# Pieces of the fill work laid evenly over the head steps of a transformer decoder layer, with transposes in the scores' banks

## The chip, the cores and the metric

The program runs on one core of one Trainium2 chip. The time is the device time of one launch in microseconds (us), the median of three runs. A TensorE instruction is a matmul or a transpose; VectorE, ScalarE and GpSimd work beside it, and SyncE (SP) only issues DMAs.

## The reference, cut to what matters

One post-norm decoder layer over x of 16 batches x 256 rows x 512, all in fp32:

```
x = LN(x + attn(x))            # LN(y) = layernorm, q,k,v of 16 heads of 32, causal, out @ wo, + x
x = LN(x + xattn(ctx, ctx, x)) # per-head 32x32 projections, key mask, softmax(e/sqrt(512)), @ Wo.T + bo
x = LN(x + ffn(x))             # router softmax over 8 experts; each takes its 512 best rows of 4096:
                               # gelu(x@W1+b1)@W2+b2, times the route value, added back
```

The first two lines are the attention phase of the kernel, the third its expert phase. The change touches the attention phase alone.

## The kernel before, in words

**Loop.** `attention_phase` is software-pipelined over batches. Iteration i (i = -1 to 17; 3 to 14 in a hardware loop) has two halves of 16 steps p = 0 to 15, one step for each head. The self half is the self attention of batch i, the cross half is the cross attention of batch i-1. Each engine has its own stream written out by hand in this order, and streams meet only at semaphores.

**A head** h goes through: `scores` on TensorE at step h-2 (two steps ahead) into one of three PSUM banks `scp`; `row_max` on VectorE; `exponentiate` on ScalarE (two halves, each with a row sum) into `pr`; `transpose_probs` on TensorE at step h into one of two banks `ptp`; `copy_probs` to `pt` at step h+1, on ScalarE for odd self heads and every fourth cross head, on VectorE else. `scores` waits until the exponential three heads back has read its bank. After each four heads come `weigh` (probabilities times v), `widen` on GpSimd and `spread_sums` (the inverse sums turned onto the partitions), and `normalize`.

**Fills.** Between a step's transposes and the next step's scores TensorE does other work of the layer in whole units, into two PSUM banks `fp` that alternate. Self half: kx0, kx1 (cross keys, p 0, 1), x1t0, x1t1 (x1 transposed, p 2, 3), wox0, wox1 (cross output projection of the batch before, p 7, 8), vx0, vx1 (context transposed, p 9, 10), x2t0, x2t1, logit (router, p 13 to 15). Cross half: yt0, yt1 (the next batch's normalized rows transposed, p 0, 1), q0, q1, k0, k1 (p 4 to 7), wo0, wo1 (self output projection, p 9, 10), v0, v1 (p 12, 14). Each result is taken out by ScalarE or VectorE, q and k as a high and a low part (`high_part` on ScalarE, then `low_part` on VectorE). Steps 2 to 6 and 11, 12 of the self half have hardly any fill.

**Stacking.** A head's 32 rows of q and k, high and low, must lie in fixed groups of 32 partitions. SP's `stack` does this by DMA from SBUF to SBUF: 16 copies of 128 KB for q and then 16 for k, each from 32 partitions to 32 partitions. For the self half of batch i+1 it waits for q0 and q1, issues q's 16, waits for k0 and k1, and issues k's 16; the first `scores` of the next self half, at cross step 14, waits for all 32. The same is done for the cross half during the self half (first k, then q; `scores` at self step 14). GpSimd writes y's split into the same `xt` buffers from which the cross q's are copied, so it waits for the cross stacking.

Of the kernel before, what the change touches and what calls it, by code (L numbers as in the profile page):

```python
# [27 lines left out]
H = 16  # L28
# [31 lines left out]
def parts(i):  # L60
# [9 lines left out]
FILLS = [(n, p, k % 2, how) for k, (n, p, how) in enumerate([  # L70
    ("kx0", "prep", "split"), ("kx1", "prep", "split"),
    ("x1t0", "prep", "split"), ("x1t1", "prep", "split"),
    ("wox0", "post", "sum"), ("wox1", "post", "sum"),
    ("vx0", "prep", "whole"), ("vx1", "prep", "whole"),
    ("x2t0", "post", "whole"), ("x2t1", "post", "whole"),
    ("logit", "post", "whole"),
    ("yt0", "qkv", "whole"), ("yt1", "qkv", "whole"),
    ("q0", "qkv", "split"), ("q1", "qkv", "split"),
    ("k0", "qkv", "split"), ("k1", "qkv", "split"),
    ("wo0", "wo", "sum"), ("wo1", "wo", "sum"),  # L80
    ("v0", "qkv", "whole"), ("v1", "qkv", "whole"),
])]
# [49 lines left out]

def wait(eng, sem, n):

    if not isinstance(n, int) or n > 0:
        eng.wait_ge(sem, n)
# [11 lines left out]
def attention_phase(nc, io, x2_dram, acc_dram, logit_dram):  # L148
    ctx = ExitStack()
    with ctx:  # L150
# [22 lines left out]
        qs = {k: sb(f"qs_{k}", [P, H, T], F32R) for k in ("self", "cross")}  # L173
        ks = {k: sb(f"ks_{k}", [P, H, T], F32R) for k in ("self", "cross")}
# [28 lines left out]
        scp = [ctx.enter_context(nc.psum_tensor(f"scores{k}", [P, 512], F32)) for k in range(3)]  # L203
        ptp = [ctx.enter_context(nc.psum_tensor(f"probsT{k}", [P, 512], F32)) for k in range(2)]
        orp = ctx.enter_context(nc.psum_tensor("outT", [P, 512], F32))
        fp = [ctx.enter_context(nc.psum_tensor(f"fill{k}", [P, 512], F32)) for k in range(2)]
# [25 lines left out]
        copied = [sem(f"copied{p}") for p in range(2)]  # L232
# [7 lines left out]
        full = [sem(f"fill_full{k}") for k in range(2)]  # L240
        emptied = [sem(f"fill_emptied{k}") for k in range(2)]
# [20 lines left out]
        fused_wox = [scp[2], ptp[0], ptp[1], orp]  # L262
# [9 lines left out]

        def turn(kind, h):

            return (h + (kind == "cross")) % 3

        def turn_before(i, kind, h):

            n = heads_before(i, kind)
            if h >= 3 or (kind == "cross" and at(i, kind, -1)):  # L280
                return n + h - 2
            return n + (-1, 0, -2)[h] if at(i, kind, -1) else n

        def on_act(kind, h):

            return h % 4 == 1 if kind == "cross" else h % 2 == 1

        def score_bank(kind, h):
            return scp[turn(kind, h)]
# [23 lines left out]
        def _(sp):  # L313
# [76 lines left out]
        def _(pe):  # L390
# [4 lines left out]
            def scores(i, kind, h):  # L395
                n = heads_before(i, kind)
                s = score_bank(kind, h)
# [5 lines left out]
                wait(pe, exped, turn_before(i, kind, h))  # L403
# [3 lines left out]
                for t in range(TT):  # L407
                    last = nc.tensor.matmul(s[:, t * T:(t + 1) * T], qs[kind][:, h, t * P:(t + 1) * P], ks[kind][:, h, :],  # L408
# [7 lines left out]
            def transpose_probs(i, kind, h):  # L416
                n = heads_before(i, kind)
                pe.wait_ge(exped, n + h + 1)
                wait(pe, copied[h % 2], heads_before(i, kind, 2) + h // 2)
                for k in range(TT):  # L420
                    for t in range(TT):
# [3 lines left out]
                        last = nc.tensor.transpose(ptp[h % 2][:, col:col + P],  # L425
# [3 lines left out]
            def weigh(i, kind, g):  # L429
# [4 lines left out]
                n = heads_before(i, kind, 2) + HG // 2 * (g + 1)  # L434
                for half_copied in copied:
                    pe.wait_ge(half_copied, n)
# [17 lines left out]
            def fill_bank(i, name):  # L454

                k, n = fill(i, name)
                wait(pe, emptied[k], n)
                return fp[k], full[k]

            def out_projection(i, name, kind, t):  # L460
                w = wo[kind]
                ps, is_full = fill_bank(i, name)
                for c in range(C):
                    last = nc.tensor.matmul(ps[:, :], ot[kind][:, c, t * P:(t + 1) * P], w[:, c, :], start=c == 0, stop=c == C - 1)  # L464
                last.then_inc(is_full, 1)
# [18 lines left out]
            def projection(i, name, w, k):  # L484

                ps, is_full = fill_bank(i, name)
                for m in range(2):
                    o = (2 * k + m) * P
                    for c in range(C):
                        for n, (a, x) in enumerate(((0, 0), (0, 1), (1, 0))):  # L490
                            last = nc.tensor.matmul(ps[:, m * T:(m + 1) * T], w[a][:, c, o:o + P], xt[x][:, c, :],
                                                    start=m == 0 and c == 0 and n == 0, stop=c == C - 1 and n == 2,
                                                    skip_group_check=True)
                last.then_inc(is_full, 1)

            def fuse_cross():

                for n in range(3):
                    last = nc.tensor.transpose(scp[0][:, n * P:(n + 1) * P], bdraw[:, n, :], ident[:])
                last.then_inc(turned, 1)  # L500
                pe.wait_ge(turned_sb, 1)
                nc.tensor.matmul(scp[1][:, 0:P], bdturn[:, 1, :], bdturn[:, 0, :], start=True, stop=True).then_inc(fused, 1)
# [4 lines left out]
            def fill_first(i, p):  # L507
                have = parts(i)
                if p == 0 and isinstance(i, int) and i == 1:
                    pe.wait_ge(wsplit, 5)  # L510
# [4 lines left out]
                if p in (2, 3) and have["prep"]:  # L515
                    if p == 2:
                        pe.wait_ge(done["x1"], i * TT)
                    transpose_chunks(i, f"x1t{p - 2}", x1, p - 2)
# [1097 lines left out]
```

## Time and profile before

| | |
|---|---|
| median of three runs | 2336.21 us (2332.59 to 2341.34) |
| the profiled execution | 2335.0 us, of which span 2333.3 us |
| mean granted TensorE clock | 0.955 |
| TensorE busy | 2038.2 us (87%) |
| VectorE, ScalarE, GpSimd busy | 1248.4, 1084.9, 376.1 us |

The attention phase is the first 1468 us or so of the span: TensorE's first router transpose of the expert phase (line 1151) starts at 1467.68 us. Clock is TensorE's granted clock as a share of full speed: 1.00 is 2.4 GHz, 0.50 is 1.2 GHz. Busy shares are sums over stages with different limits, so the rows further below are taken inside the attention phase. In a timeline row the numbers are the start and the length in us; "x8" is a count of instructions, and "[0.72 <-ACT pr L754]" says that the engine was idle 0.72 us before and what ended that. The modelled end of a matmul overlaps the next one's start, so that a piece's length in TensorE's order is read from start to start.

### The profile page before, as it was taken

The numbers are of one execution on the slowest core, as the hardware profiler recorded it, in microseconds if no ns is written. First come the engines' busy times: TensorE is split into PE (matmuls) and PEld (weight loads), VectorE is DVE, ScalarE is ACT, GpSimd is POOL, SyncE is SP. The second block draws the span as 40 slices with busy tenths as digits, with TensorE's granted clock in tenths as the row PEclk, the third lists the DMA queues.
The fourth block names the chain that finished last, engine by engine and source line by source line (L and its number), as shares of the span: only waits on it lengthen the run. The fifth ranks groups of instructions, "written<-read, shape, count | busy, mean of one in ns | idle before, by whom it ended". The sixth has DMA issues, their size and how long they took to land. (4 is left out here: it accounts for less than half of the span.)

```text
span 2333.3 us, 42178 instructions
## 1 busy us (share of the span) xinstructions
PE 2038.2 (87%) x13311; PEld 1523.3 (65%) x13311; DVE 1248.4 (54%) x2790; ACT 1084.9 (46%) x3081; POOL 376.1 (16%) x476
## 2 busy tenths in 40 slices
PE   3769989989989999998998986159999999999996
PEld 3546666666765665666666654048787887887884
DVE  1355555566556556556556564654544435444466
ACT  2345564565555555556456543013444434434442
POOL 1111121211111111112121110010101101101033
PEclk9889999999999999999999998569999999999998
DMA  5354555546456456455554632213324423243274
GB/s 159 81 143 110 150 130 131 136 122 148 118 133 160 106 139 154 108 146 144 123 142 122 139 90 68 81 73 109 98 88 130 148 90 119 83 140 121 90 242 177
DMA packets 202249, 290.98 MB, mean 125 GB/s; under 512 B 22088, under 2 KB 159688, under 8 KB 193608
## 3 DMA queue, kind: packets, MB, share of 16 engines
q1 hardware_dynamic: 194952, 272.32, 42.6%
q0 software_dynamic: 7232, 17.83, 2.9%
q8 instruction: 36, 0.59, 0.1%
q14 instruction: 29, 0.24, 0.0%
HBM read 122.16 MB, written 33.69 MB: 67 GB/s over the span
## 5 line engine op out<-in xcount | busy, mean ns | idle before, releaser
L754 ACT ACTIVATE pr<-scores,nmax 128x256 f32<-128x256 f32 (+1 forms) x1024 | 449.8, 451 | 162.6 <-DVE nmax L610 93.6
L425 PE MATMUL probsT<-ident,pr 128*128 128x128 f32 x1792 | 291.8, 280 | 103.1 <-ACT pr L754 101.4
L618 DVE COPY pt<-probsT 128x512 f32<-128x512 f32 (+1 forms) x320 | 201.8, 631 | 185.4 <-PE outT L442 170.2
L425 PEld LDWEIGHTS probsT<-ident,pr 128*128 128x128 f32 x1792 | 199.1, 141 | 134.1 <-ACT pr L754 96.4
L1477 ACT ACTIVATE h<-h,b1t 128x512 f32<-128x512 f32 x128 | 88.1, 688 | 402.8 <-PE h L1224 401.0
L1364 DVE TENSOR_TENSOR h_lo<-h,h_hi 128x512 fp32r<-128x512 f32 x128 | 88.7, 693 | 331.1 <-ACT h_hi L1481 331.1
L606 DVE TENSOR_REDUCE nmax<-scores 128x2 f32<-128x512 f32 x256 | 174.4, 681 | 73.3 <-PE scores L408 73.0
L754 ACT ACTIVATION_READ_ACCUMULATOR pr<-scores,nmax 128x1 f32 x1024 | 211.5, 207 | 0.0
L1194 PE MATMUL y<-w_hi,h_hi 128*128 128x512 f32 x512 | 205.6, 402 | 0.5
L1224 PE MATMUL h<-fxt_hi,w_hi 128*128 128x512 f32 x512 | 200.9, 392 | 1.4 <-DVE fxt_lo L1353 1.4
L1224 PE MATMUL h<-fxt_lo,w_hi 128*128 128x512 f32 x512 | 199.9, 391 | 0.0
L1224 PE MATMUL h<-fxt_hi,w_lo 128*128 128x512 f32 x512 | 199.9, 390 | 0.0
L1194 PE MATMUL y<-w_hi,h_lo 128*128 128x512 f32 x512 | 199.8, 390 | 0.0
L1194 PE MATMUL y<-w_lo,h_hi 128*128 128x512 f32 x512 | 199.5, 390 | 0.0
L886 POOL COPY rspread<-rinv 128x256 f32<-128x256 f32 x128 | 53.4, 417 | 864.5 <-DVE rinv L622 864.5
L408 PE MATMUL scores<-ks_self,qs_self 128*128 128x256 f32 x512 | 133.5, 342 | 21.4 <-DMA ks_self<-kp_lo 21.2
L408 PE MATMUL scores<-ks_cross,qs_cross 128*128 128x256 f32 x512 | 152.0, 378 | 0.0
L763 ACT COPY pt<-probsT 128x384 f32<-128x384 f32 (+1 forms) x192 | 99.8, 520 | 80.4 <-PE probsT L425 80.3
L464 PE MATMUL fill<-wox,ot_cross 128*128 128x512 f32 x256 | 129.0, 653 | 1.3 <-DVE ot_cross L628 0.9
L563 PE MATMUL fill<-wv,xtf 128*128 128x512 f32 x256 | 120.2, 614 | 0.0
L1522 POOL DMA_INDIRECT xin<-x_rows,nidx x32 | 42.8, 1337 | 464.8 <-DVE nrv L1332 457.5
L408 PEld LDWEIGHTS scores<-ks_self,qs_self 128*128 128x128 f32 x512 | 79.8, 191 | 54.6 <-issue 39.8
(228 smaller groups left out, 4248.3 us busy)
## 6 DMA issues: line engine op xcount, KB each, us to landing
w1raw<-in_w SPq DMA_DIRECT2D x32, 1024.0 KB, 5.4
w2raw<-in_w SPq DMA_DIRECT2D x32, 1024.0 KB, 4.9
qs_self<-qp_hi SPq DMA_DIRECT2D x128, 128.0 KB, 2.5
qs_self<-qp_lo SPq DMA_DIRECT2D x128, 128.0 KB, 2.5
ks_self<-kp_hi SPq DMA_DIRECT2D x128, 128.0 KB, 2.6
ks_self<-kp_lo SPq DMA_DIRECT2D x128, 128.0 KB, 2.8
ks_cross<-kp_hi SPq DMA_DIRECT2D x128, 128.0 KB, 2.6
ks_cross<-kp_lo SPq DMA_DIRECT2D x128, 128.0 KB, 2.7
```

Source lines behind the costliest of these rows:

```text
L408: last = nc.tensor.matmul(s[:, t * T:(t + 1) * T], qs[kind][:, h, t * P:(t + 1) * P], ks[kind][:, h, :], start=kind == "self" and t == 0, ...
L425: last = nc.tensor.transpose(ptp[h % 2][:, col:col + P], pr[h % 2][:, t * T + k * P:t * T + (k + 1) * P], ident[:])
L464: last = nc.tensor.matmul(ps[:, :], ot[kind][:, c, t * P:(t + 1) * P], w[:, c, :], start=c == 0, stop=c == C - 1)
L563: last = nc.tensor.matmul(ps[:, :], xtf[:, c, t * P:(t + 1) * P], wv[:, c, :], start=c == 0, stop=c == C - 1)
L606: last = nc.vector.tensor_reduce(nmax[:, h, :], s[:, :].rearrange("p (t k) -> p t k", t=TT), AX.X, ALU.max, negate=True)
L618: nc.vector.tensor_copy(pt[h % HG][:, 0:w], ptp[h % 2][:, 0:w]).then_inc(copied[h % 2], 1)
L754: last = nc.scalar.activation(pr[h % 2][:, t * T:t * T + w], score_bank(kind, h)[:, t * T:t * T + w], ACT.Exp, bias=nmax[:, h, t:t + 1], a ...
L763: nc.scalar.copy(pt[h % HG][:, 0:w], ptp[1][:, 0:w]).then_inc(copied[1], 1)
L1194: last = nc.tensor.matmul(yp[s][:, :], hp[k][a][:, s * P:(s + 1) * P], w2[g % 2][x][:, m, :], start=f == 0 and n == 0, stop=f == FC - 1 an ...
L1224: last = nc.tensor.matmul(hps[k][:, :], w1[g % 2][a][:, c, m * P:(m + 1) * P], xt[x][:, c, :], start=c == 0 and n == 0, stop=c == C - 1 an ...
L1364: nc.vector.tensor_tensor(hp[f % 2][1][:], h[:, :], hp[f % 2][0][:].bitcast(F32), ALU.subtract).then_inc(h_split, 1)
L1477: nc.scalar.activation(h[:, :], hps[f % 2][:, :], ACT.Gelu_apprx_tanh, bias=b1t[:, e, f:f + 1]).then_inc(gelu, 1)
```

## The change

- Every fill is cut into pieces (a quarter of a q or k projection, one 128-row chunk of an output or value projection, half of the logits), and the pieces are spread over nearly all 32 steps.
- The y chain (yt0, yt1, v0) moves from the cross half to self steps 9 to 14; `v1` runs from cross step 15 to self step 3 of the next iteration; wo0, wo1 move to cross steps 11 to 15; q0 is at cross steps 1 to 3, q1 at 4 to 6, k0 at 6 to 8, k1 at 9 and 10.
- Scores and transposes of a head share one bank of four (`hb`), so `scores` of head h waits for the copy of head h-4 in place of an exponential; the bank won is a third fill bank.
- `x2t` goes into the `qp` high buffer in place of `xtf`.
- `qs` and `ks` are laid out as [partition, group, chunk, row], so that one copy of `stack` writes 4 KB in a row per partition where it wrote four rows of 1 KB. Number, bytes, partitions and order of the copies stay.
- On GpSimd: y's split and the root for x2 come between the widenings of the self half, `x1res` after them, the root for x1 in the next iteration, the context's split ahead of the third cross widening.

```diff
-FILLS = [(n, p, k % 2, how) for k, (n, p, how) in enumerate([
+FILLS = [
+    ("kx0", "prep", 0, "split"), ("kx1", "prep", 1, "split"),
+    ("x1t0", "prep", 0, "split"), ("x1t1", "prep", 1, "split"),
+    ("wox0", "post", 2, "sum"), ("wox1", "post", 1, "sum"),
...
-        qs = {k: sb(f"qs_{k}", [P, H, T], F32R) for k in ("self", "cross")}
-        ks = {k: sb(f"ks_{k}", [P, H, T], F32R) for k in ("self", "cross")}
+        qs = {k: sb(f"qs_{k}", [P, HG, C, T], F32R) for k in ("self", "cross")}
+        ks = {k: sb(f"ks_{k}", [P, HG, C, T], F32R) for k in ("self", "cross")}
...
-                                dst[HD * j:HD * (j + 1), :, :].rearrange("p (c g) q -> p c g q", g=HG)[:, :, g, :].bitcast(F32),
+                                dst[HD * j:HD * (j + 1), g, :, :].bitcast(F32),
...
-                wait(pe, exped, turn_before(i, kind, h))
+                four_back = (i, kind, h - HG) if h >= HG else at(i, kind, h - HG)
+                if four_back:
+                    act = on_act(*four_back[1:])
+                    pe.wait_ge(copied[act], copies_by(act, *four_back))
...
+                if p in (1, 2, 3) and has_use(i - 1, "v1"):
+                    value_projection(i - 1, 1, (p,))
...
+                    if p in (5, 6, 7):
+                        out_projection(i, "wox0", "cross", 0, ((0,), (1,), (2, 3))[p - 5])
+                    if p in (8, 9, 10):
+                        out_projection(i, "wox1", "cross", 1, ((0,), (1,), (2, 3))[p - 8])
+                if p in (9, 11) and have["qkv"]:
...
+                    transpose_chunks(i, f"yt{(p - 9) // 2}", xln, (p - 9) // 2)
+                if p in (11, 12, 13, 14) and have["qkv"]:
+                    value_projection(i, 0, (p - 11,))
+                if p in (13, 14) and have["prep"]:
+                    context_rows(i, p - 13)
...
+                    if p in (1, 2, 3):
+                        projection(i, "q0", ((0, 1), (2,), (3,))[p - 1])
+                    if p in (4, 5, 6):
+                        projection(i, "q1", ((0,), (1, 2), (3,))[p - 4])
+                    if p in (6, 7, 8):
+                        projection(i, "k0", ((0,), (1, 2), (3,))[p - 6])
+                    if p in (9, 10):
+                        projection(i, "k1", ((0, 1), (2, 3))[p - 9])
...
+                    if p in (11, 12, 13):
+                        out_projection(i, "wo0", "self", 0, ((0, 1), (2,), (3,))[p - 11])
+                    if p in (13, 14, 15):
+                        out_projection(i, "wo1", "self", 1, ((0,), (1, 2), (3,))[p - 13])
+                if p == 15 and have["qkv"]:
+                    value_projection(i, 1, (0,))
...
+                if p in (4, 7) and have["qkv"]:
+                    low_pair(i, "q", (p - 4) // 3, qp)
+                if p in (9, 11) and have["qkv"]:
+                    low_pair(i, "k", (p - 9) // 2, kp)
...
+                if have["qkv"]:
+                    split_y(i, 0)
+                if have["self"]:
+                    widen(i, "self", 2)
+                if have["post"]:
+                    ln_root("x2", i - 2)
+                if have["qkv"]:
+                    split_y(i, 1)
+                if have["self"]:
+                    widen(i, "self", 3)
```

## Rows read from the trace of the kernel before

**Rows 1.** The head of the page: span and number of instructions.

```profile
span 2333.3 us, 42178 instructions
```

**Rows 2.** Windows: width, busy of PE, PEld, DVE, ACT, POOL; clock, DMA share, GB/s.

```profile
1087.97:1171.41 83.44, 76.79 (x566) 55.05 (x564) 49.90 (x117) 47.00 (x168) 15.64 (x22) 1.00 0.54 135
...
242.21:1337.91 1095.70, 1010.29 (x7334) 721.08 (x7334) 645.71 (x1503) 610.61 (x2171) 202.66 (x285) 0.99 0.54 133
```

**Rows 3.** TensorE's waits, 242.21 to 1337.91 us: total, times, longest.

```profile
PE probsT L425 <- ACT pr L754: 83.2, 103, 1.4
```

**Rows 4.** Timeline of GpSimd: x1res in iteration 2.

```profile
242.21 2.50 POOL L907 TENSOR_TENSOR x1res<-x,bo 128x512 f32<-128x512 f32 x2 [8.03 <-DVE x L667]
```

**Rows 5.** Timeline of TensorE, late cross half of one iteration.

```profile
707.91 3.60 PE L464 MATMUL fill<-wo,ot_self 128*128 128x512 f32 x8
711.35 0.38 PE L405 MATMUL scores<-maskb,identb 128*128 128x512 bf16 x1
...
712.24 0.38 PE L405 MATMUL scores<-maskb,identb 128*128 128x512 bf16 x1
...
716.66 1.07 PE L442 MATMUL outT<-pt,v_cross 128*32 128x256 f32 x16
717.66 0.39 PE L405 MATMUL scores<-maskb,identb 128*128 128x512 bf16 x1
```

**Rows 6.** Timelines of TensorE and VectorE: first instruction after k1; k1's low part.

```profile
700.48 0.39 PE L405 MATMUL scores<-maskb,identb 128*128 128x512 bf16 x1
...
701.29 0.69 DVE L643 TENSOR_TENSOR kp_lo<-fill,kp_hi 128x512 fp32r<-128x512 f32 x1 [1.74 <-ACT kp_hi L773]
```

**Rows 7.** Timeline of SP: self k stacking (first iteration, then later), one plain load.

```profile
56.96 5.14 SPq L339 DMA_DIRECT2D ks_self<-kp_lo  x8
...
705.97 5.13 SPq L339 DMA_DIRECT2D ks_self<-kp_hi  x8
711.15 5.16 SPq L339 DMA_DIRECT2D ks_self<-kp_lo  x8
...
726.44 0.38 SPq L352 DMA_DIRECT2D xln<-in_x  x1
```

**Rows 8.** Timeline of TensorE: the first scores of all, after the first stacking.

```profile
64.28 0.77 PE L408 MATMUL scores<-ks_self,qs_self 128*128 128x256 f32 x2 [10.55 <-DMA ks_self<-kp_lo]
```

**Rows 9.** Windows in a stacking and in the weight loads; the latter's packets.

```profile
743.00:752.00 9.00, 9.00 (x60) 5.48 (x58) 3.46 (x9) 1.96 (x7) 1.15 (x1) 1.00 0.87 198
6.00:9.00 3.00, 0.00 (x0) 0.00 (x0) 0.00 (x0) 0.00 (x0) 0.00 (x0) 1.00 1.00 327
DMA packets 945, 0.98 MB, mean 327 GB/s; under 512 B 23, under 2 KB 940, under 8 KB 940
```

**Rows 10.** Windows around TensorE's wait for the first cross stacking (158.6 to 165.5).

```profile
162.00:165.50 3.50, 0.00 (x0) 0.00 (x0) 0.00 (x0) 0.00 (x0) 0.00 (x0) 0.50 0.92 215
165.50:168.70 3.20, 3.19 (x13) 2.87 (x14) 1.77 (x4) 1.69 (x8) 0.00 (x0) 0.50 0.69 270
```

**Rows 11.** Timeline of TensorE, middle of a self half.

```profile
745.09 3.60 PE L464 MATMUL fill<-wox,ot_cross 128*128 128x512 f32 x8
748.62 0.86 PE L442 MATMUL outT<-pt,v_self 128*32 128x256 f32 x16
749.41 0.50 PE L408 MATMUL scores<-ks_self,qs_self 128*128 128x256 f32 x2
...
750.21 0.60 PE L529 MATMUL fill<-ident,ctxt 128*128 128x128 f32 x4
750.57 0.48 PE L408 MATMUL scores<-ks_self,qs_self 128*128 128x256 f32 x2
```

**Rows 12.** Timelines of GpSimd (half of y's split) and VectorE (x2 normalized).

```profile
679.63 0.62 POOL L919 CAST xt_hi<-xtf 128x512 fp32r<-128x512 f32 x1 [4.19 <-ACT xtf L824]
680.39 1.28 POOL L921 TENSOR_TENSOR xt_lo<-xtf,xt_hi 128x512 fp32r<-128x512 f32 x1
...
755.02 1.03 DVE L638 TENSOR_SCALAR x<-x,mv_x,rstd_x 128x512 f32<-128x512 f32 x2
```

More of the change, by code:

```diff
@@ L130, in heads_before, with on_act, copies_by @@
     return i * (2 * H // per) - (H // per if kind == "self" else 0)
+def on_act(kind, h):
+    return h % 4 == 1 if kind == "cross" else h % 2 == 1
+def copies_by(act, i, kind, h):
+    if isinstance(i, int):
+        slots = {k: sum(parts(j)[k] for j in range(FIRST, i)) for k in ("self", "cross")}
+        slots["self"] += kind == "cross" and parts(i)["self"]
+    else:
+        slots = {"self": i + (kind == "cross"), "cross": i - 1}
+    each = {k: sum(on_act(k, j) == act for j in range(H)) for k in slots}
+    return (slots["self"] * each["self"] + slots["cross"] * each["cross"]
+            + sum(on_act(kind, j) == act for j in range(h + 1)))
 def wait(eng, sem, n):
@@ L238, in attention_phase @@
         normed = sem("normed")
[L240 to L241 removed]
+        full = [sem(f"fill_full{k}") for k in range(3)]
+        emptied = [sem(f"fill_emptied{k}") for k in range(3)]
         high_out = sem("high_out")
@@ L555, in fill_second @@
-                if p in (9, 10) and have["wo"]:
-                    if p == 9:
-                        pe.wait_ge(normed, heads_before(i, "self", HG) + G)
-                    out_projection(i, f"wo{p - 9}", "self", p - 9)
-                if p in (12, 14) and have["qkv"]:
-                    t = (p - 12) // 2
-                    ps, is_full = fill_bank(i, f"v{t}")
-                    for c in range(C):
-                        last = nc.tensor.matmul(ps[:, :], xtf[:, c, t * P:(t + 1) * P], wv[:, c, :],
-                                                start=c == 0, stop=c == C - 1)
-                    last.then_inc(is_full, 1)
@@ L703, in slot @@
+                if p == 15 and have["wo"]:
+                    was_emptied(dve, i, "wo0")
+                    ln_stats("x1", x1, i, 0)
             def slot(i, kind, filler):
@@ L834, in fill_second @@
-                if p == 9 and isinstance(i, int) and i == FIRST:
-                    fuse_cross()
-                if p in (13, 15):
-                    t = (p - 13) // 2
-                    if t == 0 and have["self"]:
-                        act.wait_ge(weighted, heads_before(i, "self", HG) + G)
-                    whole(i, f"v{t}", v["self"][:, t, :], bank(f"v{t}")[:, :])
+                if p in (14, 15) and have["prep"]:
+                    if p == 14:
+                        wait(act, weighted, heads_before(i, "self", HG))
+                    whole(i, f"vx{p - 14}", v["cross"][:, p - 14, :], bank(f"vx{p - 14}")[:, :])
@@ new lines, in fill_second @@
+            def fill_second(i, p):
+                have = parts(i)
+                if p == 0 and have["post"]:
+                    whole(i, "x2t0", pair(x2t, 0), pair_bank("x2t0"))
+                if p == 1 and have["qkv"]:
+                    if have["self"]:
+                        act.wait_ge(weighted, heads_before(i, "self", HG) + G)
+                    whole(i, "v0", v["self"][:, 0, :], bank("v0")[:, :])
+                if p == 2 and have["post"]:
+                    whole(i, "x2t1", pair(x2t, 1), pair_bank("x2t1"))
+                if p == 4 and have["post"]:
+                    wait(act, stored_logits, 16 * (i - 2))
+                    filled(act, i, "logit")
+                    nc.scalar.activation(logits, bank("logit")[0:E, 0:T], ACT.Identity,
+                                         bias=bs[:, 0:1]).then_inc(frees("logit"), 1)
+                if p in (4, 7) and have["qkv"]:
+                    if p == 4 and not have["prep"] and i >= 0:
+                        act.wait_ge(stacked["self"], (i + 1) * 2 * HG * HG * 16)
+                    high_part(i, f"q{(p - 4) // 3}", pair(qp[0], (p - 4) // 3))
+                if p in (9, 11) and have["qkv"]:
+                    if p == 9 and have["prep"]:
+                        act.wait_ge(stacked["cross"], i * 2 * HG * HG * 16)
+                    high_part(i, f"k{(p - 9) // 2}", pair(kp[0], (p - 9) // 2))
@@ L936, in body @@
                                             ALU.subtract).then_inc(ctx_split, 1)
+                if have["cross"]:
+                    widen(i, "cross", G - 2)
             steps(pool, body)
```

325 lines of the change are left out of this document (152 added, 173 removed).

## The prediction, as it was made before the run

> **What bounds the kernel now.** I read the head of the page first [rows 1], then windows over whole iterations of the attention phase. The x1res of iterations 2 and 15 start at 242.21 and 1337.91 us [rows 2, 4], so 13 iterations take 1095.7 us: 84.3 us each. In that stretch TensorE is busy 1010.3 of 1095.7 us, VectorE 645.7, ScalarE 610.6 [rows 2]. TensorE is the bound, and it is idle 6.6 us an iteration. The view of waits says for what: 83.2 us in 103 times for a head's exponential, 1.4 us at most each time [rows 3]. That is 6.4 us an iteration, eight short waits in steps that have no fill to cover the chain scores, maximum, exponential. There is a second, smaller loss: the clock is 0.99 over the stretch. In an iteration that holds 1.00 throughout, TensorE is busy 76.8 of 83.4 us [rows 2]. So 76.8 us is TensorE's own work for an iteration, and 84.3 - 76.8 = 7.5 us is all that an even layout could win: 98 us over 13 iterations.
>
> The expert phase is untouched and counts nothing.
>
> **The change, part by part.**
>
> *The fills laid evenly.* The work stays (same instructions, cut into more pieces), so 76.8 stays. 76.8 over 32 steps is 2.4 us a step. A head needs ScalarE 47.0/32 = 1.5 us and VectorE 49.9/32 = 1.6 us a step [rows 2], so with two steps from scores to transposes a chain that now waits up to 1.4 us has some 2 x 2.4 us. I take the 6.4 us of waits as gone, with 0.3 us left. Bounds: 0 and 3 us left (rival 4).
>
> *Scores wait for the copy four heads back, not for the exponential three back.* The copy of head h-2 is queued on VectorE or ScalarE in the step before; scores(h+2) come a whole step after its transposes. At 2.4 us a step I cost it at nothing; were the cover gone, it would show as TensorE waiting on `pt`. Third fill bank: nothing by itself.
>
> *What is late next: the self stacking.* This is the step on which I decide. SP's k copies start when k1's low part is written. k1 now ends TensorE's step 10, so step 11 begins at once. In the kernel before, k1's end at 700.48 is followed by the high part on ScalarE and the low part at 701.29 + 0.69 [rows 6]: 1.5 us, 1.6 with the semaphore. Sixteen copies take 5.13 + 5.16 = 10.3 us to issue, 0.645 us each, back to back [rows 7]. From the end of the last issue to the scores that wait for it: 56.96 + 5.14 = 62.10 to 64.28, 2.2 us [rows 7, 8]. Sum: the k's have landed 1.6 + 10.3 + 2.2 = 14.1 us after step 11 begins. The scores that wait for them are the first thing in step 14. In between TensorE has steps 11, 12, 13: a cross head is 712.24 - 711.35 = 0.89 us, a whole wo projection 711.35 - 707.91 = 3.44, a weighing 717.66 - 716.66 = 1.00 [rows 5]. Three heads, 2 + 1 + 2 of a projection's 4 chunks and one weighing are 2.67 + 4.30 + 1.00 = 8.0 us. So TensorE stands still 14.1 - 8.0 = 6.1 us in each iteration. In the kernel before k1 ends step 7, six steps ahead of step 14, with both wo projections and v0 behind it. The change puts k1 three steps later and takes v0 out from behind it. q's copies are no help or harm: q1's low part is ready at step 7, four steps (four heads, seven quarter projections, a weighing, near 10 us) before step 11, so their 10.3 us end as k's begin.
>
> *The new layout of qs and ks.* It makes rows of 4 KB out of four of 1 KB. Does a copy get shorter? In the stacking the DMA engines are 0.87 busy at 198 GB/s. In the weight loads packets of the same size (940 of 945 under 2 KB) run at 327 GB/s, over 128 partitions [rows 9]. So the packets' size isn't what holds the stacking back; each copy touches 32 partitions on either side, and that stays. I take 0.645 us as before. Bounds: 0.38, what SP needs to issue any load [rows 7], and 0.645. Between them: fewer packets may fill the 0.13 in which the engines are idle, which gives 0.56.
> The Trainium skill has a rule for this ("SBUF — State Buffer", "Door 1: The DMA port swizzle"): what a DMA reaches depends on how many of 16 ports its partitions cover, and 32 neighbouring partitions cover 8, for about 218 GB/s. The trace agrees (198 GB/s). By the rule 128 KB can't take less than 0.60 us, the k's 9.6 us and the wait 5.4 us in place of 6.1.
>
> *The clock after the wait.* In the wait for the first cross stacking TensorE was idle 158.6 to 165.5; the clock was 0.50 from 162.0 and stayed so for the 3.2 us of work up to 168.7 [rows 10], which loses 1.6 us. A wait of 6 us in every iteration should do the same: 1.7 us, from 0 to 3.4. The drops of the kernel before go in return (they are in the 84.3).
>
> *The cross stacking and GpSimd.* kx1 is ready at self step 2 as before, 1.6 us in; 32 copies 20.6 us; landing 2.2: step 2 + 24.4 us. The first half of y's split now waits for it (before, it came in the cross half, long after). The split is 680.39 + 1.28 - 679.63 = 2.0 us, and behind it on GpSimd are the third widening (0.5) and x2's root (1.0); VectorE's normalization of x2 at step 13 waits for the root and takes 1.0 [rows 12]; behind that in VectorE's queue is the row maximum of head 15 (0.6), then its exponential (1.0), then TensorE's transposes in step 15: 24.4 + 2.0 + 0.5 + 1.0 + 1.0 + 0.6 + 1.0 = 30.5 us. TensorE has from step 2 to there: 12 self heads at 0.80 and one at 0.8, six sets of four transposes at 0.36, two output projections at 3.53 [rows 11], six chunks of a value projection at 0.88 (a quarter of 3.53), three weighings at 0.79, four spreads at 0.22, and 0.45 of the scores of step 15: 28.8 us. So a second wait of up to 1.7 us; I take 1.0 (bounds 0 and 2.5), as any earlier delay of TensorE eats into it.
>
> *Both ends of the pipeline.* Iterations -1 and 0 have few heads. q now follows y without TensorE's idle stretch of 3.3 us in iteration 0, with v0 in the self half instead: -4 us once (bounds -8 and 0). The last iterations are bound by the stacking and keep their length.
>
> **The sum.** 76.8 + 0.3 + 6.1 + 1.7 + 1.0 = 85.9 us against 84.3: +1.6. I take 0.3 off for a part of the engines' idle share in the stacking (all of it would be 16 x 0.085 = 1.4): +1.3. 13 iterations make +17, with -4 at the start +13 us on the profiled execution's 2335.0 us (span 2333.3 and 1.7 around it): 2348. The median of the runs shown is 1.2 us above that execution, so 2349 us.
>
> **Rivals.**
> 1. *The stacking gets fast.* If a copy of 4 KB rows takes SP's 0.38 us, the k's land 1.6 + 6.1 + 2.2 = 9.9 us after step 11 begins: wait 1.9, no second wait, clock nearly full. 76.8 + 0.3 + 1.9 + 0.3 = 79.3 us, -5.0 each, -65 - 4: 2267. For it: rows are four times longer and more packets cost more. Against: the 327 GB/s of short packets [rows 9]. Chance 0.12.
> 2. *The wait is there but cheaper,* copies at 0.56 (a wait of 4.7), the clock dropping for less, no second wait: 76.8 + 0.3 + 4.7 + 0.9 = 82.7, -1.6 each, -21 - 4: 2311. For: the engines are idle 0.13 of the stacking [rows 9]. Chance 0.15.
> 3. *Slower: GpSimd's queue decides.* From the point at which y's split starts over 1.7 us after step 12 begins, the third widening and x2's root are late, and the wait before step 15 takes its full 2.5 us, with the clock at 0.50 for two stretches (3.2): 76.8 + 0.3 + 6.1 + 3.2 + 2.5 = 88.9, +4.6 less what overlaps (1): 2379. Against: steps 3 to 8 have slack on GpSimd. Chance 0.13.
> 4. *The change doesn't do what it says:* VectorE, with wo1's sum, statistics and x1's normalization now added to self steps 0 to 2, stays the cause of 3 us of waits for exponentials. 85.9 + 2.7 = 88.6, less what it saves of the second wait (1.0): +3.3, 2375. Chance 0.10.
>
> **How the numbers follow.** The forecast gets 0.50, with a range of its own of 2328 to 2372. 0.5% is 12 us, about what a measurement of this kernel can tell from no change: 2324.5 and 2347.9 are the edges. Faster: rival 1 (0.12), most of rival 2 (0.12), an edge of the forecast (0.04): 0.28. Same: 0.24 of the forecast, the rest of 2 and a bit of 4: 0.28. Slower: 0.22 of the forecast, rivals 3 and 4: 0.44. The range leaves out rival 1 and the tail of 3 and 4: 2290 to 2385.
>
> **What would show it.** In the changed kernel's waits of TensorE: `scores <- DMA ks_self<-kp_lo` some 6 us long, once an iteration, at cross step 14, and hardly any `probsT <- ACT pr` left. SP's rows of 8 copies of k still 5 us long: if they are 3 us, rival 1 holds. The clock at 0.50 right after the wait. GpSimd's `xt_hi<-xtf` released by the cross stacking, and TensorE waiting for an exponential near self step 15. A stacking wait under 3 us at 0.6 us a copy would prove my count of steps 11 to 13 wrong.

## The result, and the profile after

The changed kernel takes 2381.73 us (2380.75 to 2382.51, four runs); the kernel before takes 2338.78 us beside it (2332.59 to 2342.53, four runs). The ratio is 1.0195, with an interval of 1.0169 to 1.0221: slower by about 43 us. The forecast was 2349 us, so the sign and the range held, but the size didn't: the time lies above the likeliest case's own range (2328 to 2372), and next to rival 3 (2379).

The head of the page of the changed kernel: span, busy time by engine, DMA packets of the whole program.

```profile
span 2380.1 us, 41913 instructions
...
PE 2062.6 (87%) x13221; PEld 1535.1 (64%) x13311; DVE 1273.0 (53%) x2790; ACT 1087.5 (46%) x3081; POOL 372.6 (16%) x476
...
DMA packets 103945, 290.98 MB, mean 122 GB/s; under 512 B 22088, under 2 KB 28616, under 8 KB 95304
```

The whole loss lies in the attention phase: the first router transpose of the expert phase starts at 1514.12 us in place of 1467.68, 46.4 us later. Windows of the changed kernel (width, busy of PE, PEld, DVE, ACT, POOL; clock, DMA share, GB/s): thirteen iterations, one of them, and four short stretches, the last of which runs into the next iteration (TensorE's order is the same in each).

```profile
253.00:1402.88 1149.88, 1034.52 (x7239) 733.89 (x7317) 668.94 (x1502) 610.31 (x2168) 195.79 (x281) 0.95 0.52 127
694.96:783.71 88.75, 80.27 (x559) 56.81 (x565) 51.74 (x117) 47.09 (x169) 15.41 (x22) 0.94 0.52 127
...
735.70:737.00 1.30, 0.00 (x0) 0.00 (x0) 0.00 (x0) 0.00 (x0) 0.00 (x0) 0.50 0.47 101
737.00:742.50 5.50, 5.46 (x15) 3.46 (x16) 2.52 (x6) 2.10 (x9) 0.00 (x0) 0.52 0.00 0
...
780.10:782.10 2.00, 0.05 (x2) 0.02 (x1) 2.00 (x6) 0.99 (x5) 0.17 (x1) 1.00 0.00 0
...
783.50:786.90 3.40, 3.40 (x26) 2.30 (x26) 0.69 (x1) 1.71 (x6) 2.69 (x3) 0.54 0.00 0
```

Thirteen iterations took 1095.7 us before [rows 2] and take 1149.88 now: 88.45 in place of 84.28 us each, +54 in all. What lies before and behind them gives 8 us back (46.4 - 54.2 = -7.8). In the one iteration shown TensorE is busy 80.27 us and idle 8.5. Its clock is 0.50 at the end of the first long wait (735.70 to 737.00) and 0.52 over the 5.5 us of work behind it. Through the second it stays 1.00 (780.10 to 782.10), and is 0.54 over 3.4 us of work that begin more than 1 us after it. At full speed that work would be 2.6 and 1.6 us shorter (0.48 x 5.5 and 0.46 x 3.4). 80.27 less these 4.2 is 76.1, TensorE's own work.

What the 8.5 us are is read from TensorE's waits in the changed kernel, from 698 to 788 us (total, times, longest):

```profile
PE head L410 <- DMA ks_self<-kp_lo: 5.3, 1, 5.3
PE head L426 <- ACT pr L806: 2.5, 3, 2.0
PE head L410 <- DVE pt L655: 0.7, 1, 0.7
```

Before, there was one kind of wait, 103 short ones for exponentials [rows 3]. Now there are three kinds. The timelines of SP, VectorE and TensorE in the changed kernel show the first:

```profile
723.52 0.39 PE L407 MATMUL head<-maskb,identb 128*128 128x512 bf16 x1
724.33 0.69 DVE L680 TENSOR_TENSOR kp_lo<-fill,kp_hi 128x512 fp32r<-128x512 f32 x1 [1.04 <-ACT kp_hi L825]
725.11 4.95 SPq L339 DMA_DIRECT2D ks_self<-kp_hi  x8
730.11 5.04 SPq L339 DMA_DIRECT2D ks_self<-kp_lo  x8
729.88 1.88 PE L465 MATMUL fill<-wo,ot_self 128*128 128x512 f32 x4
737.04 0.79 PE L410 MATMUL head<-ks_self,qs_self 128*128 128x256 f32 x2 [5.28 <-DMA ks_self<-kp_lo]
```

k1 ends at 723.52. The low part is ready 1.5 us later, the sixteen copies take 10.0 us (0.627 each, where it was 0.645 [rows 7]), and they have landed 1.9 us after the last issue. TensorE has work until 731.76 (8.2 us) and stands still until 737.04.

The second wait, before self step 15, is read in the timelines of GpSimd, VectorE, ScalarE and TensorE of the same kernel:

```profile
772.28 0.80 PE L410 MATMUL head<-ks_self,qs_self 128*128 128x256 f32 x2
774.79 0.62 POOL L944 CAST xt_hi<-xtf 128x512 fp32r<-128x512 f32 x1 [9.37 <-DMA qs_cross<-xt_lo]
775.55 1.27 POOL L946 TENSOR_TENSOR xt_lo<-xtf,xt_hi 128x512 fp32r<-128x512 f32 x1
776.77 0.39 POOL L935 COPY rspread<-rinv 128x256 f32<-128x256 f32 x1
777.59 0.69 POOL L929 TENSOR_TENSOR rstd_x<-vare_x,half 128x2 f32<-128x2 f32 x1
778.23 0.61 POOL L944 CAST xt_hi<-xtf 128x512 fp32r<-128x512 f32 x1
778.99 1.28 POOL L946 TENSOR_TENSOR xt_lo<-xtf,xt_hi 128x512 fp32r<-128x512 f32 x1
778.31 2.23 DVE L675 TENSOR_SCALAR x<-x,mv_x,rstd_x 128x512 f32<-128x512 f32 x2 [2.50 <-POOL rstd_x L929]
780.47 0.28 DVE L646 TENSOR_REDUCE nmax<-head 128x1 f32<-128x128 f32 x1
781.11 0.37 ACT L806 ACTIVATE pr<-head,nmax 128x128 f32<-128x128 f32 x1 [2.16 <-DVE nmax L647]
782.08 0.55 PE L426 MATMUL head<-ident,pr 128*128 128x128 f32 x3 [1.95 <-ACT pr L806]
```

Read it downwards: self step 12 begins with the scores at 772.28. GpSimd has been idle 9.37 us until the cross stacking lands at 774.79, and only then splits half of y, widens and takes x2's root. VectorE has been idle 2.50 us for that root and then normalizes x2, beside GpSimd's second half of the split. Behind the normalization in VectorE's queue is the row maximum of head 15, then comes its exponential, then the transposes of step 15, 1.95 us late.

### The profile page after: what moved, and what is told of

Same layout as the page of the kernel before. It is cut to its first block and busy times, and to the rows that moved or that the text cites. A ratio compares the mean times of both kernels' runs of the same rounds, so it can differ in the third digit from the quotient of the medians.

```text
span 2380.1 us, 41913 instructions
## 1 busy us (share of the span) xinstructions
PE 2062.6 (87%) x13221; PEld 1535.1 (64%) x13311; DVE 1273.0 (53%) x2790; ACT 1087.5 (46%) x3081; POOL 372.6 (16%) x476
## 2 busy tenths in 40 slices
DMA packets 103945, 290.98 MB, mean 122 GB/s; under 512 B 22088, under 2 KB 28616, under 8 KB 95304
## 5 line engine op out<-in xcount | busy, mean ns | idle before, releaser
L806 ACT ACTIVATE pr<-head,nmax 128x256 f32<-128x256 f32 (+1 forms) x1024 | 452.6, 456 | 205.6 <-DVE nmax L647 170.8
L426 PE MATMUL head<-ident,pr 128*128 128x128 f32 x1792 | 296.0, 284 | 41.4 <-ACT pr L806 41.3
L655 DVE COPY pt<-head 128x512 f32<-128x512 f32 (+1 forms) x320 | 202.2, 632 | 143.8 <-PE outT L442 141.1
L410 PE MATMUL head<-ks_self,qs_self 128*128 128x256 f32 x512 | 173.7, 422 | 121.3 <-DMA ks_self<-kp_lo 108.9
L426 PEld LDWEIGHTS head<-ident,pr 128*128 128x128 f32 x1792 | 208.7, 145 | 54.5 <-ACT pr L806 53.1
L643 DVE TENSOR_REDUCE nmax<-head 128x2 f32<-128x512 f32 x256 | 175.2, 684 | 117.5 <-PE head L410 116.8
L806 ACT ACTIVATION_READ_ACCUMULATOR pr<-head,nmax 128x1 f32 x1024 | 216.1, 211 | 0.0
L410 PE MATMUL head<-ks_cross,qs_cross 128*128 128x256 f32 x512 | 152.9, 381 | 14.5 <-DMA qs_cross<-xt_lo 14.5
L465 PE MATMUL fill<-wo,ot_self 128*128 128x512 f32 x256 | 143.9, 682 | 0.0
L815 ACT COPY pt<-head 128x384 f32<-128x384 f32 (+1 forms) x192 | 99.9, 520 | 79.7 <-PE head L426 77.0
```

The lines of the kernel that those rows point to most:

```text
L426: last = nc.tensor.transpose(hb[h % HG][:, col:col + P], pr[h % 2][:, t * T + k * P:t * T + (k + 1) * P], ident[:])
L643: last = nc.vector.tensor_reduce(nmax[:, h, :], s[:, :].rearrange("p (t k) -> p t k", t=TT), AX.X, ALU.max, negate=True)
L655: nc.vector.tensor_copy(pt[h % HG][:, 0:w], hb[h % HG][:, 0:w]).then_inc(copied[False], 1)
L806: last = nc.scalar.activation(pr[h % 2][:, t * T:t * T + w], hb[h % HG][:, t * T:t * T + w], ACT.Exp, bias=nmax[:, h, t:t + 1], accum_out= ...
L815: nc.scalar.copy(pt[h % HG][:, 0:w], hb[h % HG][:, 0:w]).then_inc(copied[True], 1)
```

## The experiments

Each was run beside the kernel before on the same chip, and each ratio is to that kernel.

**e2_root: GpSimd's order.** Both halves of y's split come after the third widening and x2's root:

```diff
-                if have["qkv"]:
-                    split_y(i, 0)
                 if have["self"]:
                     widen(i, "self", 2)
                 if have["post"]:
                     ln_root("x2", i - 2)
+                if have["qkv"]:
+                    split_y(i, 0)
                 if have["qkv"]:
                     split_y(i, 1)
```

> The changed kernel, with the third widening and the root for x2 ahead of the first half of y's split on GpSimd. Theory (the wait of 1.95 us for the exponential of head 15 comes from y's split waiting for the cross stacking with the root behind it): that wait and the clock drop after it (3.4 us at 0.50, 1.7 us lost) go, 3 to 3.7 us an iteration, 2335 to 2345. Rival (VectorE's own load in self steps 12 to 15 makes the wait): it stays, 2375 to 2385. The wait for the self stacking stays 5.3 us in either.

Measured: 2334.73 us, ratio 0.9994 (0.9978 to 1.0009), 47 us less than the changed kernel; an iteration is 85.3 us. Its waits of TensorE from 246.90 to 1357.16 us, one iteration as a window, and GpSimd's and VectorE's timelines:

```profile
PE head L410 <- DMA ks_self<-kp_lo: 69.9, 13, 6.4
PE head L410 <- DVE pt L655: 9.6, 13, 0.7
PE head L426 <- ACT pr L806: 6.5, 26, 0.3
```

```profile
674.14:759.44 85.30, 78.81 (x566) 55.94 (x565) 51.59 (x117) 46.98 (x169) 15.62 (x23) 0.96 0.54 132
```

```profile
751.49 0.69 POOL L929 TENSOR_TENSOR rstd_x<-vare_x,half 128x2 f32<-128x2 f32 x1
752.69 0.61 POOL L944 CAST xt_hi<-xtf 128x512 fp32r<-128x512 f32 x1 [0.50 <-DMA qs_cross<-xt_lo]
753.44 1.26 POOL L946 TENSOR_TENSOR xt_lo<-xtf,xt_hi 128x512 fp32r<-128x512 f32 x1
753.66 2.07 DVE L675 TENSOR_SCALAR x<-x,mv_x,rstd_x 128x512 f32<-128x512 f32 x2
```

The second wait is gone: no wait for an exponential is longer than 0.3 us. Of the 3.45 us that an iteration loses, about 2 are the wait and 1.46 are TensorE's busy time (80.27 to 78.81): the slow stretch behind it, read as 1.6 us from the windows above. The root is done before the split begins. The normalization still takes 2.07 us beside the split, and nobody waits for it. So the second wait came from the order on GpSimd. It is worth 47 us, as much as separates the changed kernel from the one before; what is then left of the loss cancels the gain.

**e5_early: k earlier.** e2_root, with the q and k projections in cross steps 1 to 8 in equal halves and `wo` in 9 to 14; the high and low parts follow:

```diff
-                    if p in (9, 10):
-                        projection(i, "k1", ((0, 1), (2, 3))[p - 9])
+                    if p in range(1, 9):
+                        projection(i, ("q0", "q1", "k0", "k1")[(p - 1) // 2], ((0, 1), (2, 3))[(p - 1) % 2])
...
-                    if p in (11, 12, 13):
-                        out_projection(i, "wo0", "self", 0, ((0, 1), (2,), (3,))[p - 11])
-                    if p in (13, 14, 15):
-                        out_projection(i, "wo1", "self", 1, ((0,), (1, 2), (3,))[p - 13])
+                    if p in (9, 10, 11):
+                        out_projection(i, "wo0", "self", 0, ((0, 1), (2,), (3,))[p - 9])
+                    if p in (11, 12, 13, 14):
+                        out_projection(i, "wo1", "self", 1, (p - 11,))
```

> The kernel of e2_root (changed kernel, root ahead of y's split) with the same pieces laid otherwise in the cross half: q0, q1, k0, k1 in steps 1 to 8, two quarters a step, wo0 and wo1 in steps 9 to 14. k1 ends at step 8 in place of 10, with 10.9 us of TensorE's work ahead of step 14 in place of 8.0. Theory (the wait is the k copies' length less the work between k1 and step 14): 1.6 + 10.0 + 2.2 - 10.9 = 2.9 us of wait in place of 5.4, with a shorter stretch at clock 0.50: 2.5 to 3.5 us an iteration less than e2_root, 2285 to 2305. Rival (the loss lies in the cut pieces or in how TensorE runs beside the copies, not in the wait's place): same as e2_root, 2328 to 2338.

Measured: 2246.41 us (2240.92 to 2250.85), ratio 0.9607 (0.9577 to 0.9636). Its waits of TensorE over 13 iterations, and one iteration as a window:

```profile
PE head L410 <- DMA ks_self<-kp_lo: 22.6, 13, 3.7
```

```profile
639.93:718.67 78.74, 76.03 (x560) 54.22 (x565) 51.35 (x117) 46.82 (x169) 15.67 (x22) 1.00 0.58 143
```

The gain over e2_root is 88 us, twice what I expected. The wait is 1.5 us in the iteration shown in place of 5.3, and the clock no longer falls: 1.00 over the iteration, TensorE busy 76.03 in place of 78.81. So an iteration wins 3.8 us of standing still and another 2.8 of slow clock. The wait came out at 1.5 and not at the 2.9 expected because TensorE's work between k1 and step 14 is 13.0 us (664.00 to 676.97 in its timeline) where I had counted 10.9; the low part is ready 0.9 us later than I had counted (2.4 us after k1).

**e11_early_noroot: are the two waits independent?** e5_early with GpSimd's order of the changed kernel put back (the edit of e2_root, reversed).

> The kernel of e5_early with GpSimd's order as in the changed kernel (first half of y's split ahead of the third widening and of the root for x2). Theory (the two waits are independent): the wait of some 2 us before self step 15 and its stretch at clock 0.50 come back, 3.4 us an iteration above e5_early: 2280 to 2300. Rival (it was a consequence of the stacking wait): 2242 to 2252.

Measured: 2294.11 us (two runs), ratio 0.9824 (0.9800 to 0.9848). Its waits of TensorE over 13 iterations:

```profile
PE head L426 <- ACT pr L800: 30.3, 38, 2.3
PE head L410 <- DMA ks_self<-kp_lo: 21.6, 13, 3.2
```

The second wait is back, the first stays short, and it costs 47.7 us, where it cost 47.0 between the changed kernel and e2_root. The two waits add up.

**e1_alt: the order of the copies.** The changed kernel, each copy writing into the other half of the partitions from the one before; the half that it reads from alternates too, but for two of the fifteen steps:

```diff
-                    for j, part in enumerate(order):
-                        for g in range(HG):
+                    for n in range(HG * HG):
+                        j = n // 2 % 2 + 2 * (n % 2)
+                        g = (j + n // 4) % HG
+                        part = order[j]
```

> The changed kernel, with the 16 copies of each stacking issued in another order: source and destination alternate between partitions 0-63 and 64-127 from copy to copy. Theory (the 32 partitions that a copy touches hold it back, and the wait for the self stacking, 5.3 us an iteration, with the clock drop behind it, is most of the loss): neighbouring copies no longer compete, SP's rows of 8 copies fall from 5.0 us toward 3.1 (0.38 each), the wait falls to about 1.6 us, the wait of 1.95 us before self step 15 goes as the cross stacking lands 7 us earlier, and the clock holds nearly 1.00: an iteration of 88.5 us falls to 79 to 81, the time from 2381 to 2265 to 2290. Rival (the engines go through the queue in step, or the bytes and not the partitions are the limit): rows stay at 5.0 us and the time at 2375 to 2385.

Measured: 2370.87 us, ratio 1.0148 (1.0123 to 1.0172). A copy still takes SP about 0.63 us, as its timeline shows, and the stacking waits keep their total:

```profile
725.47 0.59 SPq L342 DMA_DIRECT2D ks_self<-kp_hi  x1
726.11 0.60 SPq L342 DMA_DIRECT2D ks_self<-kp_lo  x1
```

```profile
PE head L413 <- DMA ks_self<-kp_lo: 69.8, 13, 6.2
```

So the theory that the order limits the copies falls; that copies of one queue do not overlap would explain it, but is not shown. The time lies below the 2375 to 2385 expected for this case, too. Of the 5.4 us by which the profiled execution is shorter, 4.5 lie in the thirteen iterations (1145.38 in place of 1149.88 us), in small pieces: 2.9 of idle time and 1.6 of TensorE's busy time.

**e4_before_alt: the same order in the kernel before.**

> The kernel before with the copies in the alternating order. Theory: its steady iterations don't wait for stacking, so they stay at 84.3 us; only the three waits of the first iterations (10.6, 8.6 and 7.0 us) shrink by up to 7 us each: 2315 to 2330. Rival (no effect of the order): 2333 to 2342. If GB/s in the stacking stays at 198, the port reading is wrong or the engines go in step.

Measured: 2326.67 us, ratio 0.9962 (0.9948 to 0.9975). The time lies where it was expected, the reason doesn't: the first stacking waits are 18.7 us in place of 19.2, and the steady iteration 84.1 in place of 84.3. These two make 3 us of the 9 (0.0038 of the time). Where the rest comes from, and what in the order gives e1_alt its 11 us, stays open.

**e3_rows: the layout of `qs` and `ks`.** The changed kernel with the old layout of 1 KB rows:

```diff
-        ks = {k: sb(f"ks_{k}", [P, HG, C, T], F32R) for k in ("self", "cross")}
+        ks = {k: sb(f"ks_{k}", [P, H, T], F32R) for k in ("self", "cross")}
...
-                                dst[HD * j:HD * (j + 1), g, :, :].bitcast(F32),
+                                dst[HD * j:HD * (j + 1), :, :].rearrange("p (c g) q -> p c g q", g=HG)[:, :, g, :].bitcast(F32),
```

> The changed kernel with qs and ks laid out as in the kernel before, so that a copy writes rows of 1 KB. Theory (packet size hardly matters): a copy takes 0.645 in place of 0.627 us, the stacking wait grows by 0.3 us and the second wait by 0.6: 2385 to 2396. Rival (the long rows had been a gain that hid a worse loss): rows of 8 copies over 5.6 us and a time over 2400.

Measured: 2391.0 us (2383.23 to 2397.32), ratio 1.0245 (1.0214 to 1.0276). Timelines of SP and TensorE, then two windows:

```profile
737.49 5.13 SPq L339 DMA_DIRECT2D ks_self<-kp_lo  x8
...
745.21 0.79 PE L410 MATMUL head<-ks_self,qs_self 128*128 128x256 f32 x2 [6.30 <-DMA ks_self<-kp_lo]
...
790.46 0.55 PE L426 MATMUL head<-ident,pr 128*128 128x128 f32 x3 [2.33 <-ACT pr L806]
```

```profile
745.20:748.50 3.30, 3.29 (x12) 2.68 (x13) 1.98 (x5) 1.79 (x8) 0.00 (x0) 0.50 0.00 0
...
790.50:796.00 5.50, 5.50 (x54) 4.69 (x55) 3.04 (x6) 5.06 (x17) 2.90 (x3) 1.00 0.00 1
```

Rows four times as long are worth 0.02 us a copy (5.13/8 against 5.04/8 and 4.95/8) and 9 us in the median, although the changed kernel sends 103,945 packets and this one 202,249. The time came as expected, its parts did not. In the iteration shown the stacking wait is 6.3 us, 1.0 longer and not 0.3, and the second wait 2.3, 0.4 longer; but TensorE is busy 78.31 us in place of 80.27. Both waits are longer than in the changed kernel, and yet the slow stretch behind the first is 3.3 us in place of 5.5, and behind the second there is none. So the length of a wait alone does not say what it costs in clock.

**e10_wide: what bounds a copy.** The changed kernel with four copies of 512 KB over all 128 partitions in place of sixteen of 128 KB over 32. The rearranging of heads is left out, so the scores are of other rows; everything else runs.

```diff
-                        for g in range(HG):
-                            sp.dma_start(
-                                dst[HD * j:HD * (j + 1), g, :, :].bitcast(F32),
-                                src[part][HD * g:HD * (g + 1), :, :].bitcast(F32)).then_inc(stacked[kind], 16)
+                        sp.dma_start(dst[:, j, :, :].bitcast(F32), src[part][:, :, :].bitcast(F32)).then_inc(stacked[kind], 16)
```

> The changed kernel with each stacking's 16 copies of 32 partitions replaced by 4 copies of 128 partitions, of the same bytes in sum and the same 4 KB rows (the rows then don't go where the heads need them: the rearranging is left out, and the scores are of other data). Theory (a copy that touches 32 partitions reaches half of what 128 reach): 4 copies take 5.0 to 5.8 us in place of 10.0; the wait for the self stacking falls to 0.8 to 1.6 us, the one before self step 15 goes: 2230 to 2265. Rival (SBUF to SBUF runs at some 205 GB/s however it is laid out): 2.5 us a copy and 2375 to 2385.

Measured: 2198.98 us (two runs), ratio 0.9417 (0.9393 to 0.9440), better than expected. Windows of e10_wide, inside the k stacking and over one iteration:

```profile
643.00:644.50 1.50, 1.50 (x20) 0.50 (x18) 0.00 (x0) 0.97 (x4) 0.14 (x1) 1.00 1.01 399
644.50:646.00 1.50, 1.50 (x9) 1.18 (x10) 1.29 (x2) 0.41 (x1) 0.00 (x0) 1.00 1.01 407
...
611.86:689.39 77.53, 76.03 (x566) 54.35 (x565) 50.65 (x117) 46.97 (x169) 15.44 (x22) 1.00 0.38 146
```

The window over the changed kernel's k stacking:

```profile
726.00:736.00 10.00, 5.76 (x36) 2.92 (x35) 3.00 (x6) 2.29 (x9) 1.70 (x2) 0.97 0.90 203
```

The same bytes move at 400 GB/s in place of 203, with the DMA engines busy 1.01 and 0.90 of the time: it is not idle time between the copies that halves the rate. The Trainium skill ("SBUF — State Buffer", "Door 1: The DMA port swizzle") gives about 218 GB/s to 32 neighbouring partitions, which cover 8 of 16 ports. The trace agrees: 128 KB in 0.627 us is 209 GB/s, and nearly twice that over 128 partitions. Two other things change with the width and are not tested apart: a copy is four times as large, and every row stays on its own partition. With the stacking fast, the stacking wait is 0.2 us in the iteration shown (5.3 us over 13 iterations, in place of 70.7) and no wait for an exponential is longer than 0.5, although GpSimd's order and k1's place are the changed kernel's. An iteration is 77.5 us, 11.2 less than in the changed kernel.

**e6_three, e7_early_three, e8_before_three: fewer copies.** The product of the low parts is left out: twelve copies in place of sixteen, and scores over 96 of 128 rows. e6_three is e2_root with this, e7_early_three is e5_early with it, e8_before_three is the kernel before with it, as the control.

```diff
-                q = (qp if kind == "self" else xt, qs[kind], (0, 1, 0, 1))
-                k = (kp, ks[kind], (0, 0, 1, 1))
+                q = (qp if kind == "self" else xt, qs[kind], (0, 1, 0))
+                k = (kp, ks[kind], (0, 0, 1))
```

> The kernel of e2_root with 12 copies in place of 16 for each q and each k: the block that gives the product of the two low parts is left out (96 partitions in the scores' matmuls in place of 128). Theory: k's copies take 7.5 us in place of 10.0, the wait falls from 5.4 to 2.9: 2285 to 2305, as e5_early by another way. Rival (landing or the low part on VectorE sets the wait, not the number of copies): wait above 4.5 us, 2325 or more.

> Both edits of e5_early and e6_three (the product of the low parts is left out here too). Theory: 1.6 + 7.5 + 2.2 - 10.9 = 0.4 us of wait, the clock mostly at 1.00; an iteration is TensorE's own 76.8 us and 1 to 2.5 us of small waits: 77.8 to 79.3 in place of 85.3, 2230 to 2255. Rival (even fills bring nothing beside the stacking; other waits take its place, such as for the copy four heads back): above 2285.

> The kernel before with 12 copies in place of 16 (the product of the low parts left out). Theory: its steady iterations wait for exponentials, not for stacking, so they stay at 84.3 us; the three waits of the first iterations shrink by 5 us each at most: 2315 to 2330. Rival (DMA traffic or its place slows the steady iterations too): below 2305.

Measured: e6_three 2266.43 us, ratio 0.9698 (0.9675 to 0.9721); e7_early_three 2199.40, 0.9408 (0.9383 to 0.9433); e8_before_three 2308.60, 0.9873 (0.9846 to 0.9901). One iteration of e6_three, then of e7_early_three:

```profile
645.38:727.17 81.79, 77.89 (x560) 55.28 (x565) 51.11 (x117) 46.98 (x169) 15.58 (x23) 0.98 0.44 112
```

```profile
612.66:689.86 77.20, 75.96 (x560) 54.47 (x565) 50.91 (x117) 46.91 (x169) 15.63 (x23) 1.00 0.47 119
```

The waits of TensorE in e8_before_three over 13 iterations, and at the start:

```profile
PE probsT L425 <- ACT pr L754: 82.8, 103, 1.4
...
PE scores L408 <- DMA ks_self<-kp_lo: 9.1, 2, 5.9
```

In the kernel before, four copies fewer change the iteration by nothing (84.29 us): there the stacking was hidden. The 28 us that it is faster lie outside the thirteen iterations: the three stacking waits of the start shrink from 26.1 to 10.3 us (19.2 to 9.1 for the self half, 6.9 to 1.2 for the cross half), the rest was not followed up. In e6_three the same edit takes 3.5 us off an iteration (85.30 to 81.79), 2.6 of waiting and 0.9 of clock: there it is on the path. With both the earlier k and fewer copies no stacking wait is left. All three are faster than the ranges expected. The wait of e6_three, 2.7 us, is near the 2.9 expected; of its 68 us against e2_root 50 lie in the thirteen iterations (1060.68 in place of 1110.26 us), and I had not counted on the rest.

**e9_apply_three and e12_apply: one step of VectorE.** x1's normalization moves from self step 2 to step 3. e9_apply_three is e7_early_three with this; e12_apply is e5_early with this and leaves nothing out.

```diff
-                if p == 2 and has_use(i - 1, "wo1"):
+                if p == 3 and has_use(i - 1, "wo1"):
```

> The kernel of e7_early_three (the product of the low parts left out) with x1's normalization on VectorE at self step 3 in place of 2. Theory: the 0.7 us in which TensorE waits for the copy of head 2 once an iteration comes from that copy standing behind the normalization (1.65 us) in VectorE's queue; it goes: 77.2 to 76.5 us an iteration, 2183 to 2194. Rival: the wait moves to another head or to x1's transposes in step 4: 2196 to 2204.

> The kernel of e5_early (nothing left out) with x1's normalization at self step 3. Theory: 0.7 us an iteration less, 2232 to 2242. Rival: the self stacking's wait of 1.5 us grows by what is saved, 2244 to 2250.

Measured: e9_apply_three 2188.65 us, ratio 0.9375 (0.9357 to 0.9393); e12_apply 2237.30 us (2235.63 to 2245.27), ratio 0.9591 (0.9565 to 0.9617). One iteration of e9_apply_three:

```profile
608.25:684.76 76.51, 75.98 (x566) 54.44 (x565) 50.83 (x117) 46.88 (x169) 15.66 (x22) 1.00 0.48 120
```

The third wait, `head <- DVE pt`, 0.7 us an iteration, is gone in both: it was the copy of a head's probabilities queued behind x1's normalization on VectorE. e9_apply_three is 10.8 us faster for it. For e12_apply against e5_early (9 us) the runs overlap, but the shorter iterations (1021.49 us for thirteen in place of 1028.43) say the same. e12_apply is the fastest version that computes everything: 4% faster than the kernel before.

## Why the prediction was right in sign and short in size

The forecast for an iteration was 85.6 us (85.9 less 0.3), and 88.75 were measured in the one shown (88.45 in the mean of thirteen). By the terms of the sum:

| term | forecast | measured | shown by |
|---|---|---|---|
| TensorE's own work | 76.8 | 76.0 | 76.03 at clock 1.00 in e5_early |
| exponential waits left | 0.3 | 0.5 | waits: 2.5 less the one of 1.95 |
| stacking wait at cross step 14 | 6.1 | 5.3 | waits, timeline |
| slow clock | 1.7 | 4.2 | windows; 1.46 + 2.78 in e2_root, e5_early |
| wait before self step 15 | 1.0 | 1.95 | timeline, e2_root, e11_early_noroot |
| scores waiting for `pt` | 0 | 0.7 | waits, e9_apply_three |
| share taken off | -0.3 | in the 5.3 above | copies 10.0 in place of 10.3 |

- **The even layout does what it says.** Waits for exponentials fell from 6.4 us an iteration [rows 3] to 0.5, and TensorE's own work is 76.0; why that is 0.8 below the 76.8 of the kernel before is open. Where the stacking is out of the way it is worth 7 to 8 us an iteration (e9_apply_three, e10_wide).
- **The stacking wait was found and counted well.** Low part 1.5 (forecast 1.6), copies 10.0 (10.3), landing 1.9 (2.2), cover 8.2 (8.0). Rival 1 (copies of 0.38 us) fell at 0.627. Rival 2's shorter wait did not come either: of the 0.085 us a copy that I thought possible, 0.02 came.
- **The step that failed most is the clock, 1.7 in place of 4.2 us.** I took 3.2 us of work at half speed from one wait [rows 10]. Behind the stacking wait it was 5.5 us, and there was a second such stretch of 3.4. The upper bound that I gave, 3.4, was too low as well. What sets the length of a stretch stays open: e3_rows, with both waits longer, has 3.3 us and none.
- **The second wait, 1.0 in place of 1.95.** Its chain was named link by link and came: split 2.0, widening 0.5, root 1.0. The link that was mis-sized is VectorE's normalization of x2. I read 1.03 us for two from a row of before where GpSimd ran only one small copy beside it (755.23 to 755.78) [rows 12]; beside GpSimd's second half of the split it takes 2.23. The trace of before had a warning: x1's normalization, the same two instructions, beside GpSimd's split of the context (VectorE's and GpSimd's timelines):

```profile
634.31 1.74 DVE L638 TENSOR_SCALAR x<-x,mv_x,rstd_x 128x512 f32<-128x512 f32 x2
...
632.93 2.37 POOL L935 TENSOR_TENSOR xt_lo<-ctxt,xt_hi 128x1024 fp32r<-128x1024 f32 x1
```

  The pieces that I listed as TensorE's cover add up to 28.6 us and not 28.8, which changes little. GpSimd also started later than my count allowed: 2.5 us after step 12 began, past the 1.7 from which rival 3 decides.
- **Rival 3 is what happened.** Its condition came (2.5 us, over 1.7), and so did its full wait with two slow stretches. That its sum of 88.9 us meets the 88.75 measured is partly luck: own work, stacking wait and second wait were smaller (76.0 for 76.8, 5.3 for 6.1, 1.95 for 2.5), slow clock larger (4.2 for 3.2), and the 0.7 for `pt` was not in it. I gave it 0.13, with the argument that steps 3 to 8 have slack on GpSimd. They have, but the split waits there for a transfer (idle 9.37 us), and slack before a wait doesn't bring what is behind it forward.
- **Costed at nothing: the wait for the copy four heads back.** It is 0.7 us once an iteration. The cover of a whole step holds except where x1's normalization stands in VectorE's queue ahead of the copy. Rival 4 had the same edit in view but for exponentials, and those waits did not come.
- **The ends,** -4 us forecast, -8 measured: (88.45 - 84.28) x 13 - 8 = +46. The start came as forecast: TensorE's first cross scores of all are at 161.20 us in place of 165.56, 4.4 earlier. What I had wrong is the end, which was to keep its length: from the first cross scores of the last iteration that has them to the expert phase it is 1398.30 to 1514.12 in place of 1345.03 to 1467.68, 6.8 us shorter. (Between these two points lie fourteen iterations, +57.6; -4.4 + 57.6 - 6.8 = +46.4.)

## What to carry to other kernels

When fills are laid evenly, look for each one that starts a transfer or feeds another engine's queue, and count from its new end to the waiter; with GpSimd's order mended, k's late stacking still cost as much as the even layout won (e2_root, 0.9994). A standstill of TensorE can cost more than its length: with its slow stretch, 5.3 us of waiting cost some 8. In a queue that stands behind a transfer, put first what others wait for; a widening and a root moved ahead on GpSimd gave 47 us.

## What the runs showed that I had not expected

- A wait of 1.5 us left the clock at 1.00 (e5_early), one of 1.95 us was followed by 3.4 us at 0.54, and one of 5.3 us by 5.5 us at 0.52 (the changed kernel); but one of 2.33 us left it at 1.00, and one of 6.3 us was followed by only 3.3 us at 0.50 (e3_rows).
- VectorE's normalization of two 128x512 tiles takes 0.99 to 1.03 us with GpSimd idle or nearly so, and 2.07 to 2.24 beside GpSimd's split of the same size.
- A DMA between 32 and 32 partitions takes 0.627 us for 128 KB with rows of 4 KB, 0.64 with rows of 1 KB and about 0.63 in either order tried, while copies over 128 partitions move 400 GB/s.
